# Statistics of the last token tiles moved ahead of the convolution taps

**Profile.** One profiled execution on the slowest core, in us unless ns is written; L12 is line 12 of the kernel. 1 busy time (PEld: TensorE's weight loads), 2 busy tenths in 40 slices (PEclk: granted clock), 3 DMA queues, 4 the chain that ended last, 5 costly groups with the idle time before them and its releaser, 6 DMA issues.

```text
span 330.9 us, 6827 instructions
## 1 busy us (share of the span) xinstructions
PE 300.0 (91%) x2054; PEld 269.1 (81%) x2054; DVE 223.9 (68%) x478; ACT 171.4 (52%) x280; POOL 140.2 (42%) x192
## 2 busy tenths in 40 slices
PE   7999799998999989989786999999999999999940
PEld 5887588876887868867564999999999999999930
DVE  3287979575777579597694796766767676767620
ACT  1876245752647338441202575566656765666500
POOL 5420365204551066212115414655665556565641
PEclk9999899999999999999999799999999999999995
DMA  7948997600042100600006285766567755676131
GB/s 239 364 166 267 348 348 237 171 33 0 0 145 79 34 0 3 222 32 0 2 33 236 75 307 164 191 238 198 169 176 241 204 171 173 234 210 174 32 48 16
DMA packets 26192, 49.46 MB, mean 149 GB/s; under 512 B 1968, under 2 KB 17888, under 8 KB 26176
## 3 DMA queue, kind: packets, MB, share of 16 engines
q1 hardware_dynamic: 22192, 43.63, 39.0%
q0 software_dynamic: 3984, 5.64, 8.6%
HBM read 44.22 MB, written 5.04 MB: 149 GB/s over the span
## 4 chain that ended last, share of the span: by engine, by line
DMA 25%; issue 8%; PE 8%; DVE 7%; POOL 7%; POOLq 1%; DVEq 0%
DMA out<-xf,idx_out 23%; POOL idx_out L535 4%; PE bank L1077 4%; DMA xn<-xf_s,slot 2%; DVE spare L1254 1%; PE bank L910 1%; POOL out L556 1%; POOL xn L538 1%; DVE spare L1264 1%; POOL idx_in L535 1%; DVE x L1430 1%; DVE spare L1269 1%; DVE xf L1248 1%; PE bank L785 1%; DVE topi L1194 0%
## 5 line engine op out<-in xcount | busy, mean ns | idle before, releaser
L1077 PE MATMUL bank<-h,spare 128*128 128x128 f32 x640 | 76.5, 279 | 0.5 <-DVE h L1448 0.5
L1077 PEld LDWEIGHTS bank<-h,spare 128*128 128x128 f32 x640 | 74.8, 195 | 0.8 <-DVE h L1448 0.8
L785 PE MATMUL bank<-xhT,dense 128*128 128x256 f32 x272 | 61.1, 380 | 0.0
L1454 DVE TENSOR_TENSOR w_parts<-w2s,w_parts 128x1024 fp32r<-128x1024 f32 x40 | 47.3, 1222 | 15.6 <-ACT w_parts L738 15.6
L785 PEld LDWEIGHTS bank<-xhT,dense 128*128 128x128 f32 x272 | 50.9, 190 | 7.2
L1093 PE MATMUL bank<-w_parts,hs_hi 128*128 128x256 f32 (+1 forms) x160 | 46.9, 293 | 1.2 <-DVE xf L1515 1.2
L1095 PE MATMUL bank<-w_parts,hs_lo 128*128 128x256 f32 (+1 forms) x160 | 45.2, 282 | 0.0
L1094 PE MATMUL bank<-w_parts,hs_hi 128*128 128x256 f32 (+1 forms) x160 | 45.2, 282 | 0.0
L738 ACT CAST w_parts<-w2s 128x1024 fp32r x40 | 39.8, 1043 | 6.6 <-issue 6.6
L753 ACT CAST hs_hi<-xhT 128x512 fp32r<-128x512 f32 x40 | 24.8, 620 | 34.8 <-PE bank L1095 34.8
L1460 DVE TENSOR_TENSOR hs_lo<-xhT,hs_hi 128x512 fp32r<-128x512 f32 x40 | 27.7, 692 | 17.9 <-ACT hs_hi L753 17.6
(11 more groups left out here) (196 smaller groups left out, 446.1 us busy)
## 6 DMA issues: line engine op xcount, KB each, us to landing
spare<-in_w1T SPq DMA_DIRECT2D x19, 1024.0 KB, 5.0
w2s<-in_w2T SPq DMA_DIRECT2D x8, 1024.0 KB, 12.3
dense<-da_s SPq DMA_DIRECT2D x8, 512.0 KB, 4.2
spare<-q_s SPq DMA_DIRECT2D x4, 512.0 KB, 4.1
dense<-in_in_projT SPq DMA_DIRECT2D x1, 1160.0 KB, 6.2
dense<-in_up SPq DMA_DIRECT2D x1, 1024.0 KB, 8.3
dense<-in_down SPq DMA_DIRECT2D x1, 1024.0 KB, 11.2
out<-sh SPq DMA_DIRECT2D x4, 256.0 KB, 4.4
```

Of the source, the lines that this page charges most:

```text
L785: ins = pe.matmul(out_, l, r, start=(n == 0), stop=(n == len(pairs) - 1))
L1077: ins = pe.matmul(pH[par][n][:, j * P:(j + 1) * P], w1[par][:, k, f * P:(f + 1) * P], xT[:, par, k, :], start=(k == 0), stop=(k == KD - 1))
L1454: ve.tensor_tensor(w2_half(1 - par, 1, n), w2s[:, bass.ds(e, 1), at, :].rearrange("p e k d -> p (e k d)"), w2_half(1 - par, 0, n).bitcast( ...
```

**Timings so far.**

- median of 3 runs: 333.12 us
- profiled execution, its own time: 333.12 us
- its span in the profile: 330.9 us
- TensorE (PE) busy: 300.0 us, 91%
- VectorE (DVE) busy: 223.9 us, 68%
- ScalarE (ACT) busy: 171.4 us, 52%
- GpSimd (POOL) busy: 140.2 us, 42%
- mean granted TensorE clock: 0.976

**Computes.**

```python
xn = layernorm(x)                                    # x: 4 x 256 x 256, mean and variance per token
# branch 1: first output of the attention block
h = rmsnorm(xn) * w
z, xBC, dt = split(h @ in_proj_w.T)
xBC = silu(causal_conv(xBC, 4 taps) + conv_b)        # per channel, along the sequence
dt = softplus(dt + dt_bias)
y = selective_scan(xBC, dt, A)                       # 8 heads of 64
h = rmsnorm((y + D * xs) * silu(z)) @ out_proj_w.T + xn
a = h + top2_experts(rmsnorm(h))                     # 8 experts, 256 -> 1024 -> 256
# branch 2
f = layernorm(relu(xn @ up) ** 2 @ down + (xn @ expert) * top2_sum(xn @ gate)) * gamma + beta
out = x + a + f
```

**Modification.** The statistics of tiles 4 to 7, with their wait for the load, move on VectorE from behind the first head products to a place ahead of the first batch's convolution taps. The same instructions run. GpSimd's order is unchanged.

```diff
             ve.wait_ge(s["ld_x1"], 16)
             ln_stats(chain, HALF, HALF)
+            ve.wait_ge(s["ld_x2"], 16)
+            ln_stats(chain, 2 * HALF, TILES - 2 * HALF)
             for j in range(1, TAPS):
                 conv_tap(chain, 0, j)
                 chain.settle()
@@
             first_heads(chain, 0)
-            ve.wait_ge(s["ld_x2"], 16)
-            ln_stats(chain, 2 * HALF, TILES - 2 * HALF)
             ve.sem_inc(s["lg_ready"], 1)
```

**Forecast.** VectorE and TensorE release each other in the first batch, VectorE running without pause from the first per-head products to the gate step. 333.12 - 2.76 + 3.2 + 1.1 - 0.5, with rounding, was given as 334.3 us, range 332.7 to 335.8.

**Effect.** New time over old: 1.0068, so slower.

The changed kernel takes 335.77 us (median of 7 runs, 333.8 to 336.09) against 332.89 us before in the same rounds: the ratio is 1.0068, 95% interval 1.0042 to 1.0095. It is slower, by about 2.3 us by the ratio. Over 19 executions, these seven among them, the changed kernel's median is 335.11 us, which is 2.22 us above 332.89. The profiled execution took 334.71 us; its span is 332.8 us, against 330.9 before.

What follows compares the result with a forecast made beforehand.

Steps and rivals of the forecast that it cites:

- The load lands at 18.0 us: Third load of x, issued at 8.5 us, lands 9.5 us later; VectorE idles until then, starting the taps 3.2 us late.
- Nearly all of the delay reaches the end of the first pairs: First two head pairs: nearly all of 3.2 us arrives, ending at 36.7 against a next scan at 36.27 before.
- VectorE must wait at the gate step: First batch: VectorE reaches the gate step at 39.3, TensorE's gate products end near 40.4; what follows is some 1.6 us late.
- The fourth pair starts 1.1 us late: TensorE's fourth-pair products, first batch: 1.6 us late from the gate step, less 0.5 because they had started after being ready.
- It lasts to the end: From 45 us on TensorE is busy without a pause, so the 1.1 us delay stays to the end.
- The strongest way to the other side: FFN products partly hide the load wait, TensorE keeps its clock for the third pair: 2.76 us mostly kept, 332.2 us; faster 0.14.

**Why the prediction was right, and where its sum fell short.**

The direction was right: 334.3 us was forecast, with slower as the likeliest outcome, and 335.77 us was measured (ratio 1.0068, interval 1.0042 to 1.0095), just inside the upper end of the range, 335.8. The size was about half: 1.2 us were forecast, and the ratio gives 2.3 us. The forecast's own terms (333.12 - 2.76 + 3.2 + 1.1 - 0.5) give 334.16 us, not 334.3; rounding does not cover the 0.14 us.

**Main cause.** The statistics were moved into VectorE's 2.98 us of idle time, but ahead of the load that they need. VectorE idles 3.98 us for it and then works 2.54 us, so the convolution taps start 3.59 us late, and 3.21 us of that reach the end of the first two head pairs: more than the 2.76 us that the move takes out behind them. With the load issued two places earlier, and the statistics in the same new place, the taps started at 17.55 us as before the change (17.48), the first batch ran 1.26 us ahead of before, and the kernel took 332.76 us. With the load earlier and nothing else changed it took 332.86 us. So the statistics cost nothing in the new place once their data are there; it is the late load that makes the change slower. Behind the second pair 0.45 us are lost, and waits between VectorE and TensorE make 2.21 us of them, as told below.

**The load lands at 18.0 us.** Nearly right. The statistics started at 18.53 us after the change, and between 17.98 and 18.53 us in the executions that waited for the load in its old place. The load took 9.5 us to land, as before; it was issued at 9.01 us for 8.49, because the three loads ahead of it took SyncE 5.73 us to issue for 5.21. It stands behind about 4 MB of weights in the loads' order. The Trainium skill ("DMA: Bandwidth & Descriptors", section "Queues, rings and completion order") says that each DMA engine consumes a queue's descriptors in the order of the ring; this agrees with the load issued at 4.1 us for 9.0, whose data were there by 14.47 us for 18.53.

**Nearly all of the delay reaches the end of the first pairs.** Right: the next scan starts at 36.72 us where 36.7 was forecast, 0.45 us later than before where 0.5 was forecast. That the number is met so closely is in part luck. The taps started at 21.07 us, where 20.7 was forecast, and the row that goes through DRAM came back 4.16 us after its load was issued, 0.25 us faster than before. VectorE did not work without a pause here, as the forecast had it: it waited 1.00 us for this row before the change and 1.33 us after. Waiting for the load alone, with the statistics in their old place, started the taps at 18.43 us, delayed the fourth pair by 0.42 us, and took 333.7 us (ratio 1.0016, interval 0.9991 to 1.0041). So it takes the wait and the work behind it together.

**VectorE must wait at the gate step.** This is the step in which VectorE reads TensorE's gate products of the second batch. The wait was forecast, and is there: 2.05 us, where 1.1 us was forecast (ready at 39.3, products at 40.4). With TensorE's gate products put ahead of eight FFN products (as the trace counts them) the wait was 0.77 us, and the fourth pair started at 44.32 us for 45.42.

**The fourth pair starts 1.1 us late.** TensorE's products of the fourth head pair in the first batch started 2.21 us late; this is the term that was too small. The forecast took the gate products to end 3.72 us after VectorE leaves the second pair, at TensorE's old durations. They ended 4.45 us after it. In the changed kernel TensorE waited 2.45 us for the taps, the granted clock was 0.70 from 28 to 33 us, and the expert product (xn by the expert weights) took 3.64 us for 1.97. That is the lower of its two levels, 1.2 GHz for 2.4, for most of the stretch. TensorE entered the first pair 1.4 us behind VectorE (35.72 us, while VectorE had finished its products at 34.3), and was not caught up at the gate products. With the 2.45 us filled by five matmuls on zeros, the clock stayed at 1.00, the expert product took 1.97 us, the gate products ended 3.73 us after VectorE left the second pair, and the kernel took 334.4 us. The Trainium skill ("TensorE: Matmul & The Clock Gate", "What's actually happening") says that the throttled clock is the default state and that activity releases it; the filled wait agrees.

The miss at that point, 1.1 us, is made up of these parts: 0.73 us of clock; 0.18 us between the end of the gate products and VectorE's start, which the forecast left out; 0.14 us that it took off too much (0.5, where the fourth pair made up 0.36 of the 2.57 us by which the gate step was late); the rest is rounding. The later landing has no part in it, since the forecast had the end of the second pair right. With the wait filled the fourth pair started 1.06 us late, close to the forecast's 1.1, but there the load had landed at 17.98 us and the pairs had ended at 36.29 us, 0.4 us ahead of the forecast, so that agreement is in part luck too.

**It lasts to the end.** Right in its outcome: the delay is 2.21 us at 45 us and 2.21 us at 176 us, and 1.9 us in the spans. The reason given, that TensorE is busy without a pause from 45 us on, does not hold: it pauses five times for 0.69 to 1.51 us between 66 and 144 us before the change. These pauses are the same after it, within 0.01 us, so they took up none of the delay.

**The strongest way to the other side** was that the lower clock under the third pair would vanish and keep most of the 2.76 us, 332.2 us. The low clock did leave that place (0.60 from 39 to 43 us before, 1.00 after), but it came back ahead of the gate products, where more waits for TensorE. In its old place it cost little: the fourth pair started 0.44 us after VectorE had made it ready (43.21 for 42.77). Where the kernel before only waited for the load, the execution had no lower clock there, and the fourth pair followed the gate step by 4.04 us for 4.43: 0.39 us, in one execution each.

What is left open: the traces show 2.21 us in one execution each, which agrees with the ratio and with the median of the 19 executions (2.22 us), but executions differ by the place of low-clock stretches. With the load moved alone one showed a clock of 0.58 at 147 to 150 us, and then needed 14.47 us from VectorE's gate-logit step at 147.70 to its residual step at 162.17, where the execution before the change needed 13.31 us (146.82 to 160.13). How often the lower clock falls under the expert product is not known beyond the two executions that show it.

**What to carry to other kernels.**

Idle time on an engine is room for work only if the work's data are there: before moving work forward, read when its last input lands (issue plus time to landing), and move the load with it. When a move makes TensorE wait, work the sum out a second time with the products behind the wait at the lower clock, and ask which engine waits for them: here that was 0.7 of 2.2 us. Where a saving behind a point is larger than the next engine's slack, as here at the gate step (1.26 us kept of 2.76 with the load early), only the slack's worth arrives.

**What the runs showed that was not expected.**

- A pause of 2.45 us on TensorE, after a stretch in which it was busy throughout, was followed by a granted clock of 0.70 from 28 to 33 us in one execution, and a pause of 2.33 us by one of 0.50 in another. The same products took 1.97 us at full clock, and 3.64 and 3.62 us in these two.
- The length of a pause alone does not tell what the clock will do. A pause of 1.68 us on TensorE ahead of the third head pair was followed by a clock of 0.60 from 39 to 43 us before the change and of 0.66 with the load moved alone, but of 1.00 where the kernel before only waited for the load.
- The same load landed anywhere from 17.98 to 18.53 us in executions whose code up to there was the same. It took 9.5 to 9.6 us to land in each; what differs is when it was issued (8.4 to 9.0 us), since the three loads ahead of it took different times to issue. The row that goes through DRAM came back 4.4 us after the issue of its load in the kernel before (25.35 to 29.76 us) and 5.2 us in the run with the load moved alone (25.32 to 30.56 us). Each such difference is as large as the effects that are to be told apart, so a stage's traces must be set side by side from the point where they part.
